# Masks kept at one fixed place in SBUF, and attention's turned outputs in the turned-score banks

**Profile.** How to read it: one execution, slowest core, us unless ns; L and a number is a source line. 1 busy time by engine, 2 the same in 40 slices (tenths; PEclk the granted TensorE clock), 3 DMA queues, 4 the chain that set the end, 5 groups by cost and what they waited for, 6 DMA issues and landing times. The chain is left out here.

```text
span 2163.4 us, 39791 instructions
## 1 busy us (share of the span) xinstructions
PE 2057.6 (95%) x15976; PEld 1364.3 (63%) x15976; DVE 1443.9 (67%) x2354; ACT 1018.5 (47%) x1892; POOL 252.4 (12%) x230
## 2 busy tenths in 40 slices
PE   6999978999999999999999999999979999999998
PEld 5878855555555445555555555555668888888887
DVE  6776657888888888888888887875354344443443
ACT  4433313777777777777777766666311110111100
POOL 2554530000000000000000000001001111111111
PEclk8999985999999999999999999999989999999999
DMA  5645492333333322333334545350531000000002
GB/s 210 229 183 188 176 246 34 51 51 51 52 51 49 45 43 44 51 49 51 51 51 73 110 99 118 78 143 29 222 100 59 1 30 29 29 29 0 30 0 78
DMA packets 96181, 173.74 MB, mean 80 GB/s; under 512 B 30856, under 2 KB 43944, under 8 KB 95032
## 3 DMA queue, kind: packets, MB, share of 16 engines
q1 hardware_dynamic: 96016, 171.43, 32.8%
HBM read 108.43 MB, written 61.11 MB: 78 GB/s over the span
## 5 line engine op out<-in xcount | busy, mean ns | idle before, releaser
L1254 ACT ACTIVATE att_probs<-att_scores_t 128x512 f32<-128x512 f32 x1440 | 775.5, 602 | 326.8 <-PE att_scores_t L1154 227.8
L1315 DVE TENSOR_REDUCE att_neg_tops<-att_scores 128x2 f32<-128x1024 f32 x448 | 526.4, 1220 | 63.8 <-PE att_scores L1083 36.6
L1083 PE MATMUL att_scores<-att_qk_stack 48*128 48x512 f32 (+5 forms) x1440 | 507.9, 414 | 1.9 <-DVE att_neg_tops L1315 1.6
L1136 PE MATMUL att_scores_t<-att_qk_stack 50*128 50x512 f32 (+5 forms) x1440 | 496.1, 413 | 10.9 <-ACT att_probs L1254 9.4
L1203 PE MATMUL att_out<-att_probs,att_v_stack 128*32 128x512 f32 (+3 forms) x3840 | 387.3, 498 | 23.2 <-DVEq L1366 17.8
L1136 PEld LDWEIGHTS att_scores_t<-att_qk_stack 50*128 50x128 f32 (+1 forms) x1440 | 251.3, 187 | 208.6 <-ACT att_probs L1254 148.3
L1740 PE MATMUL ps_gate_up<-ht_all,win 128*128 128x512 f32 x1536 | 365.1, 390 | 14.2 <-ACT b_group L1786 14.2
L1740 PEld LDWEIGHTS ps_gate_up<-ht_all,win 128*128 128x128 f32 x1536 | 289.3, 188 | 74.8 <-issue 14.6
L1318 DVE TENSOR_REDUCE att_neg_tops<-att_scores 128x8 f32<-128x1024 f32 x192 | 234.3, 1224 | 88.2 <-PE att_scores L1097 86.0
L1083 PEld LDWEIGHTS att_scores<-att_qk_stack 48*128 48x128 f32 (+1 forms) x1440 | 257.7, 191 | 27.4 <-DVE att_neg_tops L1315 10.0
L1154 PE MATMUL att_scores_t<-att_masks 64*128 64x64 bf16 (+3 forms) x2016 | 265.5, 205 | 0.0
(11 more groups left out here) (149 smaller groups left out, 2158.5 us busy)
## 6 DMA issues: line engine op xcount, KB each, us to landing
q_parts<-q_parts SPq DMA_DIRECT2D x48, 512.0 KB, 2.8
att_qk_stack<-q_parts SPq DMA_DIRECT2D x144, 128.0 KB
k_parts<-q_parts SPq DMA_DIRECT2D x24, 512.0 KB, 3.9
att_qk_stack<-k_parts SPq DMA_DIRECT2D x144, 64.0 KB
att_qk_stack<-q_parts SPq DMA_DIRECT2D x18, 512.0 KB
att_qk_stack<-k_parts SPq DMA_DIRECT2D x18, 512.0 KB
h_parts<-ht SPq DMA_DIRECT2D x16, 512.0 KB, 4.6
ht_all<-h_parts SPq DMA_DIRECT2D x2, 4096.0 KB, 28.0
```

The costliest lines, as they stand in the source:

```text
L1083: mm = nc.tensor.matmul(ps_s[:, bank_s + j, to:to + width], q, k, start=not (masked and part and apart(parts)), stop=not masked)
L1136: mm = nc.tensor.matmul(ps_t[:, n % BANKS, to:to + width], k, q, start=part == 0 or not apart(STEPS[s]), stop=diagonal is None)
L1254: nc.scalar.activation(probs[:, (NS * g + s) % PROBS, map_of(g, s, e)], ps_t[:, n % BANKS], ACT.Exp, scale=layer_of(g).scale).then_inc(exp ...
L1315: nc.vector.tensor_reduce(tops[:, par, maps, to], ps_s[:, bank:bank + 2], AX.X, ALU.max, negate=True).then_inc(freed, 1)
```

**Starting point.**

| what | before |
|---|---|
| time, median of 3 (lowest to highest) | 2160.35 us (2158.6 to 2160.49) |
| profiled execution: time, span | 2165.18 us, 2163.4 us |
| PE busy in the span | 2057.6 us (95%) |
| DVE busy | 1443.9 us (67%) |
| ACT busy | 1018.5 us (47%) |
| PE busy from 350 to 1230 us (first layer of attention) | 850.81 of 880 us |
| DVE, ACT busy in that stretch | 716.86 us, 629.85 us |
| PE busy from 1230 to 1537 us (second layer of attention) | 296.57 of 307 us |

**Reference program.**

```python
xn = layernorm(x)
# branch 1
s1 = q1 @ k1.T * scale + causal;  s2 = q2 @ k2.T * scale + causal
aw = softmax(s1) - lam_full * softmax(s2)
attn = (aw @ v) * (1 - LAMBDA_INIT);  branch1 = attn @ wo.T
# branch 2
a2 = softmax(causal(q @ k.T / sqrt(32))) @ v2 @ Wo.T
gate = silu(h @ W_in.T + 0.1 * tanh(a2 @ A) * (h @ A) @ B)
branch2 = xn + (gate * (h @ W_up.T)) @ W_down.T
out = x + branch1 + branch2
```

**Modification.**

`all_masks` is one SBUF tensor at offset 227296. Projection builds the masks in it, and sends only the half masks through DRAM, to their second copy in partitions 64 to 127, during projection. Attention has no mask load. The turned outputs of both halves go to the next `ps_t` bank in the rotation; ACT copies them back to `osb`, and DVE reads them there.

```diff
-        masks = sb("masks", [P, 3, P], BF16)
-        half_masks = sb("half_masks", [P // 2, HALF_COLS], BF16)
+        masks = all_masks[:, 0:3 * P].rearrange("p (n c) -> p n c", c=P)
+        half_masks = all_masks[0:HP, 3 * P:]
...
-            sp.dma_start(masks[:], masks_dram).then_inc(masks_loaded, 16)
...
+        uses = [("rows", 0)] + [(0, s, e) for s in range(LAG) for e in range(MAPS)]
+        for g in range(GROUPS):
+            for k in range(NS):
+                at = g * NS + k + LAG
+                step = [divmod(at, NS) + (e,) for e in range(MAPS)] if at < GROUPS * NS else []
+                uses += step[:MAPS // 2] + [("out", g - 1, 1)] * (g > 0 and k == 0) + step[MAPS // 2:]
+                uses += [("rows", g + 1)] * (k == ROWS_STEP and g + 1 < GROUPS) + [("out", g, 0)] * (k == OUT0_STEP)
...
             def turn_out(g, c):
 
                 pe.wait_ge(out_read, 2 * g + c + 1)
-                bank = ps_o[:] if c else ps_s[:, free_slot()]
+                n = out_no(g, c)
+                pe.wait_ge(exped, n - BANKS + 1)
                 for q in range(HALF // P):
-                    mm = nc.tensor.transpose(bank[:, q * P:(q + 1) * P], osb[:, c, q * P:(q + 1) * P], ident[:])
-                mm.then_inc(outs_turned if c else filled, 1)
+                    mm = nc.tensor.transpose(ps_t[:, n % BANKS, q * P:(q + 1) * P], osb[:, c, q * P:(q + 1) * P], ident[:])
+                mm.then_inc(scored_t, 1)
...
-                if s == FIRST_SUM[0] and g:
-                    pe.wait_ge(outs_divided, g)
-                if s == FIRST_SUM[1]:
-                    pe.wait_ge(out_read, 2 * g + 1)
+                if s in FIRST_SUM and (g or s):
+                    pe.wait_ge(out_read, 2 * g + FIRST_SUM.index(s))
...
-            pe.wait_ge(masks_loaded, 16)
...
+            def read_turned(g, c):
+
+                n = out_no(g, c)
+                act.wait_ge(scored_t, n + 1)
+                nc.scalar.copy(osb[:, c], ps_t[:, n % BANKS]).then_inc(exped, 1)
...
             def reciprocals(g, c):
-                if c:
-                    dve.wait_ge(outs_turned, g + 1)
-                bank = ps_o[:] if c else ps_s[:, next_bank()]
-                nc.vector.reciprocal(rec[:, c], turned(bank)[:, :, D0]).then_inc(rec_done, 1)
-                return bank
+                dve.wait_ge(exped, out_no(g, c) + 1)
+                nc.vector.reciprocal(rec[:, c], turned(c)[:, :, D0]).then_inc(rec_done, 1)
...
-                nc.vector.tensor_tensor(cols(part), turned(bank)[:, :, 0:D0], over, ALU.mult).then_inc(scaled, 1)
+                nc.vector.tensor_tensor(cols(part), turned(c)[:, :, 0:D0], over, ALU.mult).then_inc(scaled, 1)
                 dve.wait_ge(scaled, 2 * g + c + 1)
-                dve.sem_inc(outs_divided if c else freed, 1)
```

More of the change, by code:

```diff
@@ L101 @@
 HALF_COLS = 4 * P + 2 * HP
+MASKS_AT = 227296
 def project_block(nc, ins, scr, w0, w1, wp, raw0, raw1, v0, v1, xin, xn, parts, ident, neg_lambda, ones_dram, masks_dram,
-                  first_stack, first_loaded, q_stored):
+                  all_masks, first_stack, first_loaded, q_stored):
     with ExitStack() as ctx:
@@ L170, in project_block @@
         masks_stored = sem("masks_stored")
+        masks_loaded = sem("masks_loaded")
         ones_set = sem("ones_set")
@@ L247, in masks_store, with masks_load @@
                 sp.wait_ge(masks_ready, 13)
-                sp.dma_start(masks_dram[:, 0:3 * P], masks[:].rearrange("p n c -> p (n c)")).then_inc(masks_stored, 16)
-                for h in range(2):
-                    sp.dma_start(masks_dram[HP * h:HP * (h + 1), 3 * P:], half_masks[:]).then_inc(masks_stored, 16)
+                sp.dma_start(masks_dram, half_masks).then_inc(masks_stored, 16)
+            def masks_load():
+                sp.wait_ge(masks_stored, 16)
+                sp.dma_start(all_masks[HP:P, 3 * P:], masks_dram).then_inc(masks_loaded, 16)
             def ones_store():
@@ L302, in _ @@
                         ones_store()
+                        masks_load()
                     if unit in TILE_AT:
@@ L310, in _ @@
                         first_load(FIRST_LOAD[unit])
-            sp.wait_ge(masks_stored, 16 * 3)
+            sp.wait_ge(masks_loaded, 16)
             sp.wait_ge(ones_stored, 16 * MAPS * 2 * S // CH)
@@ L673, in _ @@
             nc.gpsimd.tensor_copy(masks[:, 0], ident[:]).then_inc(masks_ready, 1)
-            nc.gpsimd.memset(half_masks[:], 0.0).then_inc(masks_zero, 1)
+            nc.gpsimd.memset(half_masks, 0.0).then_inc(masks_zero, 1)
             pool.wait_ge(masks_zero, 3)
@@ L842, in first_layer, with attention_block @@
     return Layer(0, 2 * B * NKV, D0, 2, 1.0 / math.sqrt(D0), True, scr["q0"], scr["k0"], v, out)
-def attention_block(nc, layers, ones_rows, neg_lambda, ident, masks_dram, first_stack, first_loaded, tiles_stored, rows,
+def attention_block(nc, layers, ones_rows, neg_lambda, ident, masks, first_stack, first_loaded, tiles_stored, rows,
                     rows_loaded, wo, wo_raw, wo_src, wo_loaded, wo_ready):
@@ L888, in attention_block @@
         kst = [stack[:, MAPS:2 * MAPS] for stack in stacks]
-        masks = sb("masks", [P, 3 * P + HALF_COLS], BF16)
         ident_b, mask_b, future_b = masks[:, 0:P], masks[:, P:2 * P], masks[:, 2 * P:3 * P]
@@ L907, in attention_block @@
         loaded = [first_loaded] + [sem(f"loaded{u}") for u in range(1, RING)]
-        masks_loaded = sem("masks_loaded")
         v_zeroed = sem("v_zeroed")
@@ L918, in attention_block @@
         scored_t = sem("scored_t")
-        outs_turned = sem("outs_turned")
-        outs_divided = sem("outs_divided")
         exped = sem("exped")
@@ L956, in maps_of, with out_no @@
             return PAIRS * first, PAIRS * first + 1
+        uses = [("rows", 0)] + [(0, s, e) for s in range(LAG) for e in range(MAPS)]
[5 more added lines that the diff above has]
+                uses += [("rows", g + 1)] * (k == ROWS_STEP and g + 1 < GROUPS) + [("out", g, 0)] * (k == OUT0_STEP)
+        number = {use: n for n, use in enumerate(uses + [("out", GROUPS - 1, 1)])}
         def turned_no(g, s, e):
-            rows = min(g + 1 + (s > ROWS_STEP + LAG), GROUPS)
-            return UNITS_T * g + MAPS * s + e + rows
+            return number[g, s, e]
         def rows_no(g):
-            return turned_no(g - 1, ROWS_STEP + LAG, MAPS - 1) + 1 if g else 0
+            return number["rows", g]
+        def out_no(g, c):
+            return number["out", g, c]
         def beside_second(g, s):
@@ L1246, in _, with exp @@
         def _(act):
-            def exp(g, s):
-                if NS * g + s >= PROBS:
+            def exp(g, s, some=range(MAPS)):
+                if some[0] == 0 and NS * g + s >= PROBS:
                     g0, t = (g, s - PROBS) if s >= PROBS else (g - 1, s - PROBS + NS)
                     act.wait_ge(summed, NS * g0 + LAST_READ[t] + 1)
-                for e in range(MAPS):
+                for e in some:
                     n = turned_no(g, s, e)
@@ L1258, in read_out @@
                 act.wait_ge(summed, NS * g + LAST_SUM[c] + 1)
+                if g:
+                    act.wait_ge(scaled, 2 * (g - 1) + c + 1)
                 nc.scalar.copy(osb[:, c], ps_o[:]).then_inc(out_read, 1)
+            def read_turned(g, c):
+                n = out_no(g, c)
+                act.wait_ge(scored_t, n + 1)
+                nc.scalar.copy(osb[:, c], ps_t[:, n % BANKS]).then_inc(exped, 1)
             def read_rows(g):
@@ L1278, in _ @@
                     if step:
-                        exp(*step)
+                        exp(*step, range(MAPS // 2))
+                    if g and k == 0:
+                        read_turned(g - 1, 1)
+                    if step:
+                        exp(*step, range(MAPS // 2, MAPS))
                     if k == ROWS_STEP and g + 1 < GROUPS:
                         read_rows(g + 1)
+                    if k == OUT0_STEP:
+                        read_turned(g, 0)
             read_out(GROUPS - 1, 1)
+            read_turned(GROUPS - 1, 1)
         @block.vector
@@ L1341, in low_tops, with turned @@
                 nc.vector.tensor_tensor(ntop[:, 1], least[:, g % 2], f32(ntop[:, 0]), ALU.subtract).then_inc(tops_split, 1)
-            def turned(bank):
-                return bank.rearrange("p (q e) -> p q e", e=32)
+            def turned(c):
+                return osb[:, c].rearrange("p (q e) -> p q e", e=32)
             def cols(t):
@@ L1349, in reciprocals, with divide @@
             def reciprocals(g, c):
-                if c:
-                    dve.wait_ge(outs_turned, g + 1)
-                bank = ps_o[:] if c else ps_s[:, next_bank()]
-                nc.vector.reciprocal(rec[:, c], turned(bank)[:, :, D0]).then_inc(rec_done, 1)
-                return bank
-            def divide(g, c, bank):
+                dve.wait_ge(exped, out_no(g, c) + 1)
+                nc.vector.reciprocal(rec[:, c], turned(c)[:, :, D0]).then_inc(rec_done, 1)
```

(18 more changed lines are left out.)

**After the run.** Run time stayed within half a per cent, down by 0.42%.

| what | before | after |
|---|---|---|
| time, median (lowest to highest) | 2159.44 us (2158.48 to 2160.49) | 2151.54 us (2150.37 to 2152.48) |
| ratio, 95% interval | | 0.9958 (0.9947 to 0.9968) |
| profiled execution: time, span | 2165.18, 2163.4 us | 2151.84, 2150.1 us |
| PE busy, ACT busy | 2057.6, 1018.5 us | 2067.3, 1060.0 us |

The change makes the kernel 7.9 us faster. The two spans differ by more, 13.3 us, mostly since in the traced execution of before PE's granted clock was still at half, 0.50 (1.2 GHz), until about 373 us, and in that of after only until about 353 us; so the stages are compared here from boundary to boundary.

A forecast was written before the change was run, and what follows sets the result against it. The prediction took TensorE to bound attention. It summed 2160.35 - 5 (start) - 15 (division wait) + 13 (first half's turn) + 0.6 (last output) to about 2154 us, range 2140 to 2165.

The forecast's parts named there:

- The mask load leaves the start: Head of attention: without the mask load TensorE can start shortly after 308.23 us, not at 313.55; about 5 us go.
- The wait for VectorE's division at the group boundary: First probability-times-value product of a group: its wait for the division goes, 32 times about 0.56 us; 15 of 17.8 us counted.
- score slots reached too early: After the group boundary: following scores reach their two slots earlier and meet VectorE there, giving back some 3 us.
- ScalarE has room for 80 copies more: ScalarE copies 80 turned outputs, some 0.59 us each, and has idle time for them.
- VectorE's later start at the first half's turn: Reciprocal and next maxima move about 0.6 us; TensorE waits 0.4 us in 32 first-layer groups, 13 us, nothing in the second.
- The last output: End of attention: ScalarE's copy of the last turned output adds 0.6 us.

**Why the kernel became 7.9 us faster, and which steps of the prediction held.**

The main cause is that two gains, the earlier start of attention (5.4 us) and the freed group boundary (18.7 us), outweigh two losses, at the turn of a group's first half (10.1 us) and where VectorE's division meets GpSimd (5.9 us). The measured medians are 2159.59 us before, 2153.96 us with the mask part alone (5.6 us less), 2140.2 us with the masks and the second half's new way, through the turned-score banks and ScalarE's copy (13.8 us less again, though two of its five runs took 2152 us), and 2151.54 us with the first half's new way as well (11.3 us more). The 13.8 us are net, since the second half's new way also makes GpSimd hold up one division, which costs the 5.9 us.

The prediction was 2154 us in a range of 2140 to 2165; the kernel took 2151.54 us. Point by point:

- **The mask load leaves the start: about 5 us forecast.** It held. TensorE began attention at 308.15 in place of 313.55 us, 5.4 us earlier, and the mask part alone gave 5.6 us.
- **The wait for VectorE's division at the group boundary: 15 of 17.8 us forecast, with some 3 us given back by score slots reached too early.** The wait went and a part came back, as argued, but the term was mis-sized. The prediction counted the 32 waits that the profile puts down to the division; in 7 groups of the second layer the same product waited 5.4 us more for it, which the profile puts down to ScalarE, so 23.2 us went. From the first group boundary to the last the kernel with the masks alone took 1094.54 us, and with the second half's new way besides it took 1075.87 us, 18.7 us less: 0.51 us in each of 29 groups of the first layer, 0.45 us in each of six of the second, and the rest where the layers meet. So 4.5 us came back; TensorE's waits for a second kind of VectorE's maxima grew by 3.6 us (4.8 us in 20 cases, against 1.2 us in 5).
- **ScalarE has room for 80 copies more.** It held: its busy time rose by 41.5 us, and with the new copies in place the turned-score products of TensorE waited less for its exps than before (1.6 us against 11.3 us). Room on the engine was not the question, but what waits behind its copy.
- **VectorE's later start at the first half's turn: 13 us forecast, as 0.4 us in the first layer's 32 groups and nothing in the second.** The mechanism was as argued: VectorE's reciprocal waits for ScalarE's copy (1.28 against 0.67 us), the next maxima move with it, and TensorE meets full score slots in 42 cases in place of 12. The loss itself stands mostly in TensorE's busy time: in the step behind the turn a score product started 0.35 us behind the turned-score product beside which it had run, and that step took 3.37 us in place of 2.89 in one group and 3.09 in place of 2.90 in the group before it. The size was some 3 us too large in sum and wrong in its parts: 0.26 us a group in the first layer and 0.40 us in the second, 10.1 us from the first boundary to the last. Undone alone, it took 11.3 us off the median; done alone, it added 10.1 us and left the kernel slower than before.
- **The last output: 0.6 us for one copy more in the chain.** It held. From ScalarE's copy of the last output to the reciprocal on it took 1.95 us, against 1.33 us before, 0.6 us more.
- **The step that was missing: what the new place of the division's operand meets.** The prediction treated the division as the same work on another tile. Before, it read the turned output from PSUM; after, it reads both inputs from SBUF, and once, while GpSimd subtracts the output weights, it took 4.33 us in place of 0.42 and stopped TensorE for 4.0 us, and the granted clock was 0.70 on average from 1470 to 1480 us, between its levels of 1.2 and 2.4 GHz. With GpSimd's split of the output weights (its cast and that subtraction) put behind that division, the end of attention shrank by 5.9 us, from 60.68 to 54.75 us, and the median fell to 2146.37 us, though three of seven runs took 2152 us. Where the same division read PSUM beside the same subtraction, with the first half alone moved, it took 0.42 us. The Trainium skill states this rule, in SBUF — State Buffer, section "Who interferes with whom": a VectorE instruction with two SBUF inputs contends with a GpSimd instruction that reads SBUF, and the later one blocks until the first is through. The traces agree: the division ended 0.28 us behind the subtraction, and the reciprocal beside it, with one SBUF input, took 0.24 us, as elsewhere.

That the sum came within 3 us is in part luck: the missed 5.9 us stand against a boundary gain taken 3.7 us too small and a first-half loss taken some 3 us too large. By the traces' terms (5.4 and 18.7 gained, 10.1 and 5.9 lost, and 0.5 lost otherwise from the last boundary to the last division) the kernel gains 7.6 us, by the medians 7.9; the difference stays open. What made two runs with the second half's new way alone, and three with the split moved, take 2152 us stays open too. With the first half left where it was, and GpSimd's split moved, the two repairs should add up; that kernel was not run.

**What to carry to other kernels.**

When an operand moves from PSUM to SBUF, list what GpSimd does at the same time, since a VectorE operation that now has two SBUF inputs can be held until a GpSimd operation ends, as the division was here, for 4.33 us in place of 0.42. When a hand-over gains an intermediate copy, cost the delay that it puts on the next engine's queue, not the copy's own busy time, and look whether that queue feeds the bottleneck through few buffers. Where a wait is put down to one engine, ask whether another wait at the same place ended just before it: 5.4 us of waits for the division stood under ScalarE's name here. A change of two halves is best measured half by half: here one half gave 13.8 us by the medians and the other took 11.3 us of it back.

**What the runs showed of the hardware that was not expected.**

Reading the turned output from SBUF made VectorE's work no shorter: the division took 0.42 us from either memory, and the reciprocal 0.25 us. And one short stop can cost more than itself: the 4.0 us in which TensorE stood still, until 1471.48 us, came with a granted clock of 0.70 from 1470 to 1480 us, and the stretch lost 5.9 us in all. Lost time can also stand as busy time: the step behind the first half's turn took 3.37 us in place of 2.89, while the profile lists one wait of 0.17 us in it for the maxima.
